# Expert layers two and four: output products turned round and made in three fp32r passes, first input products moved ahead of the gates

## The diff under test

`flip` is set for layers two and four. There the output product has the weights stationary and all 448 tokens moving, in three fp32r passes for each half of the width (six matmuls a chunk), so the sums stand in PSUM with the channels on the partitions. ScalarE makes the high parts of the down weights (128x256) and of the activations (128x448), VectorE the low parts, in rings of three; down(c) stands behind hidden(c+2). At the end of the layer the sums are copied to SBUF, turned back by eight float32 transposes, and added to x in two halves. The weights' ring is released by the casts, no longer by the output product. The input products of chunks 0 and 1 stand ahead of the gates' transposes on TensorE; only the gates' own matmul stays behind them; that holds for layer one as well, which is not gated and has one chunk. Layer three keeps its order. A memset of the activations falls away.

```diff
-        a = sb("a", [128, 2, TOK], F32)
+        a = sb("a", [128, 2, B * S if flip else TOK], F32)
         HID = WID - D
         if not low:
 
             hTp = sb("hTp", [128, 2, KC, TOK], F32R)
             wp = sb("wp", [128, 2, 2, HID], F32R)
+        if flip:
+            wdp = sb("wdp", [128, ABUF, 2, D], F32R)
+            ap = sb("ap", [128, ABUF, 2, B * S], F32R)
...
-        psy = st.enter_context(nc.psum_tensor(tag + "psy", [128, NT, D], F32))
-        logits = psw[:, 0, 0, 0:NT * ER].rearrange("p (t e) -> p t e", t=NT)
-        gps = psw[0:3 * G, 1, 0, 0:TOK // 2].bitcast(BF16)
+        psy = st.enter_context(nc.psum_tensor(tag + "psy", [128, KC, 512] if flip else [128, NT, D], F32))
+        logits = psw[:, 0, 2, 0:NT * ER].rearrange("p (t e) -> p t e", t=NT)
+        gps = psw[0:3 * G, 1, 2, 0:TOK // 2].bitcast(BF16)
...
-                    sp.wait_ge(sig["ex_down"].sem, sig["ex_down"].at(c - RING + 1))
+                    last_read = sig["ex_cast"] if flip else sig["ex_down"]
+                    sp.wait_ge(last_read.sem, last_read.at(c - RING + 1))
...
-            dve.memset(a[:, :, :], 0.0).then_inc(sig["ex_consts"].sem, 1)
+            if not flip:
+                dve.memset(a[:, :, :], 0.0).then_inc(sig["ex_consts"].sem, 1)
...
-                if c >= 2:
+                if c >= 2 and not flip:
                     dve.wait_ge(sig["ex_down"].sem, sig["ex_down"].at(c - 1))
                 src = hid if gated else sg
-                dve.tensor_tensor(tok(a[:, c % 2, :]), src[:, c % 2, :].rearrange("p (b s) -> p b s", s=S),
+                out = a[:, c % 2, :].rearrange("p (b s) -> p b s", s=S) if flip else tok(a[:, c % 2, :])
+                dve.tensor_tensor(out, src[:, c % 2, :].rearrange("p (b s) -> p b s", s=S),
                                   psw[:, c % 2, 2, 0:B * S].rearrange("p (b s) -> p b s", s=S),
                                   ALU.mult).then_inc(sig["ex_act"].sem, 1)
                 w_lo(c + 2)
+                if flip:
+                    dve.wait_ge(sig["copied"].sem, sig["copied"].at(c + 1))
+                    dve.tensor_tensor(wdp[:, c % ABUF, 1, :], w[:, c % RING, HID:WID], wdp[:, c % ABUF, 0, :], ALU.subtract)
+                    dve.tensor_tensor(ap[:, c % ABUF, 1, :], a[:, c % 2, :], ap[:, c % ABUF, 0, :], ALU.subtract)\
+                       .then_inc(sig["ex_cast"].sem, 1)
             dve.wait_ge(sig["ex_down"].sem, sig["ex_down"].at(chunks))
-            dve.tensor_tensor(core.x[:, :, :], psy[:, :, :], core.x[:, :, :], ALU.add).then_inc(sig["ex_used"].sem, 1)
+            if not flip:
+                dve.tensor_tensor(core.x[:, :, :], psy[:, :, :], core.x[:, :, :], ALU.add).then_inc(sig["ex_used"].sem, 1)
+            else:
+                dve.tensor_copy(tok(core.hT[:, 0, :]), psy[:, 0, 0:B * S].rearrange("p (b s) -> p b s", s=S))\
+                   .then_inc(sig["hT_ready"].sem, 1)
+                for g in range(2):
+                    dve.wait_ge(sig["turned"].sem, sig["turned"].at(g + 1))
+                    xs = core.x[:, 2 * g:2 * g + 2, :].rearrange("p t d -> p (t d)")
+                    dve.tensor_tensor(xs, psw[:, 0, g, :], xs, ALU.add).then_inc(sig["ex_used"].sem, 1)
...
+                if flip:
+                    if c >= ABUF:
+                        act.wait_ge(sig["ex_down"].sem, sig["ex_down"].at(c - ABUF + 1))
+                    act.activation(wdp[:, c % ABUF, 0, :], w[:, c % RING, HID:WID], ACT.Copy)
+                    act.wait_ge(sig["ex_act"].sem, sig["ex_act"].at(c + 1))
+                    act.activation(ap[:, c % ABUF, 0, :], a[:, c % 2, :], ACT.Copy).then_inc(sig["copied"].sem, 1)
+            if flip:
+                act.wait_ge(sig["ex_down"].sem, sig["ex_down"].at(chunks))
+                act.activation(tok(core.hT[:, 1, :]), psy[:, 1, 0:B * S].rearrange("p (b s) -> p b s", s=S), ACT.Copy)\
+                   .then_inc(sig["hT_ready"].sem, 1)
...
-            pe.wait_ge(sig["ex_parts"].sem, sig["ex_parts"].at(1))
-            for t in range(NT):
-                last = pe.transpose(gps[:, t * 128:(t + 1) * 128],
-                                    parts[:, t, :, :].rearrange("p n g -> p (n g)"), core.ident_b[:, :])
-            last.then_inc(sig["ex_gatesT"].sem, 1)
-            pe.wait_ge(sig["ex_consts"].sem, sig["ex_consts"].at(2))
-
-            def hidden(c):
+            def hidden_of(c):
                 loaded(pe, c)
-                if c == 0:
-                    pe.wait_ge(sig["ex_gates"].sem, sig["ex_gates"].at(1))
                 if c >= 2:
                     pe.wait_ge(sig["ex_act"].sem, sig["ex_act"].at(c - 1))
...
+            def gates_of(c):
+                if c == 0:
+                    pe.wait_ge(sig["ex_gates"].sem, sig["ex_gates"].at(1))
                 pe.matmul(psw[:, c % 2, 2, 0:B * S], rep[:, c % RING, :], tok(gT[:, :]),
                           start=True, stop=True).then_inc(sig["ex_hidden"].sem, 1)
 
+            if not low:
+                for c in range(min(2, chunks)):
+                    hidden_of(c)
+            pe.wait_ge(sig["ex_parts"].sem, sig["ex_parts"].at(1))
+            for t in range(NT):
+                last = pe.transpose(gps[:, t * 128:(t + 1) * 128],
+                                    parts[:, t, :, :].rearrange("p n g -> p (n g)"), core.ident_b[:, :])
+            last.then_inc(sig["ex_gatesT"].sem, 1)
+            pe.wait_ge(sig["ex_consts"].sem, sig["ex_consts"].at(2 - flip))
+
+            for c in range(min(2, chunks)):
+                if low:
+                    hidden_of(c)
+                gates_of(c)
+
             def down(c):
+                if flip:
+                    pe.wait_ge(sig["ex_cast"].sem, sig["ex_cast"].at(c + 1))
+                    for m in range(KC):
+                        for x, y in PASSES:
+                            last = pe.matmul(psy[:, m, 0:B * S], wdp[:, c % ABUF, x, m * 128:(m + 1) * 128],
+                                             ap[:, c % ABUF, y, :], start=(c == 0 and (x, y) == PASSES[0]),
+                                             stop=(c == chunks - 1 and (x, y) == PASSES[-1]), skip_group_check=True)
+                    last.then_inc(sig["ex_down"].sem, 1)
+                    return
                 pe.wait_ge(sig["ex_act"].sem, sig["ex_act"].at(c + 1))
...
-            hidden(0)
+            ahead = 2 if flip else 1
             for c in range(chunks):
-                if c + 1 < chunks:
-                    hidden(c + 1)
+                if 2 <= c + ahead < chunks:
+                    hidden_of(c + ahead)
+                    gates_of(c + ahead)
                 down(c)
+            if flip:
+                pe.wait_ge(sig["hT_ready"].sem, sig["hT_ready"].at(2))
+                for t in range(NT):
+                    for m in range(KC):
+                        last = pe.transpose(psw[:, 0, t // 2, (t % 2) * D + m * 128:(t % 2) * D + (m + 1) * 128],
+                                            core.hT[:, m, t * 128:(t + 1) * 128], core.ident[:, :])
+                    if t % 2 == 1:
+                        last.then_inc(sig["turned"].sem, 1)
```

More of the change, by code:

```diff
@@ L361, in stage_experts @@
     RING = 4
-    names = ("ex_logits", "ex_shift", "ex_exp", "ex_parts", "ex_gatesT", "ex_gates", "ex_consts",
+    ABUF = 3
+    flip = gated and not low
+    names = ("copied", "hT_ready", "turned", "ex_logits", "ex_shift", "ex_exp", "ex_parts", "ex_gatesT", "ex_gates", "ex_consts",
              "ex_cast", "ex_hi", "ex_lo", "ex_h_hi", "ex_hidden", "ex_silu", "ex_used", "ex_act", "ex_down", "ex_router_loaded")
@@ L567, in down @@
                 last.then_inc(sig["ex_down"].sem, 1)
-            hidden(0)
+            ahead = 2 if flip else 1
             for c in range(chunks):
-                if c + 1 < chunks:
-                    hidden(c + 1)
+                if 2 <= c + ahead < chunks:
+                    hidden_of(c + ahead)
+                    gates_of(c + ahead)
                 down(c)
+            if flip:
[6 more added lines that the diff above has]
+                        last.then_inc(sig["turned"].sem, 1)
     two = 1 + (shared == "sigmoid")
     for n, k in (("ex_logits", 1), ("ex_shift", two), ("ex_exp", two), ("ex_parts", 1), ("ex_gatesT", 1),
-                 ("ex_gates", 1), ("ex_consts", 2), ("ex_hi", chunks * (not low)), ("ex_lo", chunks * (not low)),
-                 ("ex_h_hi", 1 - low), ("ex_cast", chunks * low), ("ex_hidden", chunks),
-                 ("ex_silu", chunks), ("ex_used", 1), ("ex_act", chunks), ("ex_down", chunks),
+                 ("ex_gates", 1), ("ex_consts", 2 - flip), ("ex_hi", chunks * (not low)), ("ex_lo", chunks * (not low)),
+                 ("ex_h_hi", 1 - low), ("ex_cast", chunks * (low or flip)), ("copied", chunks * flip), ("hT_ready", 2 * flip), ("turned", 2 * flip), ("ex_hidden", chunks),
+                 ("ex_silu", chunks), ("ex_used", 1 + flip), ("ex_act", chunks), ("ex_down", chunks),
                  ("ex_router_loaded", 32)):
```

## The program it belongs to

```python
h = hidden_states.reshape(-1, 256)                  # 448 tokens
logits = h @ router_w.T                             # 16 experts
probs = softmax(logits)
top_vals, top_idx = top_k(probs, 4)
top_vals = top_vals / max(top_vals.sum(-1), 1e-9)
comb = zeros((N, 16)).at[arange(N)[:, None], top_idx].add(top_vals)
g = einsum('nh,ehi->eni', h, w_gate)                # i = 176
u = einsum('nh,ehi->eni', h, w_up)
y = einsum('eni,eih->enh', silu(g) * u, w_down)
routed = einsum('enh,ne->nh', y, comb)
shared = silu(h @ sh_gate) * (h @ sh_up) @ sh_down  # 704 wide
out = routed + sigmoid(h @ sh_gate_w) * shared
```

## Where the time went without the edit

| what | value |
|---|---|
| median of 3 runs | 2782.13 us (2778.09 to 2784.78) |
| profiled execution, its span | 2777.89 us, 2776.1 us |
| TensorE busy over the span | 88% |
| layer two: router's first matmul to the add into x | 216.41 to 369.16 us |
| layer four: the same | 2665.41 to 2769.89 us |
| granted clock of TensorE, layer two, 226 to 238 us | 0.50 |
| the same, 240 to 242 us and 260 to 340 us | 1.00 |
| layer four, 2676 to 2686 us; 2688 to 2692 us | 0.50; 1.00 |
| TensorE busy, 260 to 340 us and 2690 to 2768 us | 80.00 of 80 us, 77.98 of 78 us |
| VectorE busy in the same stretches | 31.36 and 30.14 us |
| ScalarE busy in the same stretches | 18.32 and 17.24 us |
| VectorE multiply 128x448 (L491, L495); weights' low part 128x512 (L432) | 0.62; 0.68 us |
| ScalarE silu 128x448 (L522); weights' high part 128x512 (L508) | 0.55; 0.62 us |
| last router matmul ends, low part of chunk 0 ready, layer two | 220.0, 220.1 us |
| eight 128x128 float32 transposes at the next norm (L175); copy 128x512 out of PSUM (L163) | 2.30 us; 0.69 us |

### Its profile

How to read it: one execution, slowest core, us unless ns; L and a number is a source line. 1 busy time by engine, 2 the same in 40 slices (tenths; PEclk the granted TensorE clock), 3 DMA queues, 4 the chain that set the end, 5 groups by cost and what they waited for, 6 DMA issues and landing times. The chain is left out here.

```text
span 2776.1 us, 40770 instructions
## 1 busy us (share of the span) xinstructions
PE 2451.1 (88%) x15041; PEld 1558.2 (56%) x15041; DVE 1886.2 (68%) x3196; ACT 1329.5 (48%) x1854; POOL 1058.7 (38%) x673
## 2 busy tenths in 40 slices
PE   6587979949999999999999985769999999999878
PEld 2345858835444444444444423348778778877657
DVE  2324359968888888888888824666866766676443
ACT  0112225511777777777777770334444444444211
POOL 0000017722667676777767670131331232133000
PEclk9697989965999999999999996879999999999989
DMA  9372216788243524364352002010000000000012
GB/s 285 82 178 67 88 39 199 215 174 107 40 63 54 66 40 63 48 78 57 47 70 30 31 27 72 13 51 6 19 24 18 9 21 24 6 18 13 31 44 72
DMA packets 183144, 179.72 MB, mean 65 GB/s; under 512 B 110905, under 2 KB 163240, under 8 KB 179647
## 3 DMA queue, kind: packets, MB, share of 16 engines
q1 hardware_dynamic: 182986, 177.61, 30.4%
HBM read 134.58 MB, written 42.42 MB: 64 GB/s over the span
## 5 line engine op out<-in xcount | busy, mean ns | idle before, releaser
L1279 DVE TENSOR_REDUCE qa_rmax<-qa_pa 128x1 f32<-128x500 f32 x1344 | 823.0, 673 | 142.7 <-PE qa_pa L1181 140.4
L1323 ACT ACTIVATE qa_e<-qa_pb,qa_lnb 125x896 f32<-125x896 f32 x768 | 732.7, 1006 | 231.7 <-PE qa_pb L1213 230.6
L1151 POOL CAST qa_r<-qa_e 125x1792 f16<-125x1792 f32 x384 | 646.7, 1688 | 326.4 <-ACT qa_e L1323 325.0
L1181 PE MATMUL qa_pa<-k_operand,q_operand 48*128 48x500 f32 x1536 | 538.1, 459 | 50.5 <-DMA k_operand<-k_dram 26.9
L1181 PEld LDWEIGHTS qa_pa<-k_operand,q_operand 48*128 48x128 f32 x1536 | 259.4, 196 | 355.5 <-DVE qa_rmax L1279 297.0
L1213 PE MATMUL qa_pb<-q_operand,k_operand 50*125 50x448 f32 x1536 | 401.7, 409 | 4.3 <-ACT qa_e L1323 4.2
L1225 PE MATMUL qa_pv<-qa_e,qa_ones 125*32 125x448 f32 x3072 | 371.3, 555 | 0.9 <-POOL qa_r L1151 0.9
L1647 PE MATMUL ga_ps<-ga_w,ga_ctp 128*125 128x512 f32 x1152 | 298.3, 405 | 11.9 <-DVE ga_ctp L1785 11.9
L1617 POOL TENSOR_TENSOR ga_rstd<-ga_ss,halfneg 125x4 f32<-125x4 f32 x96 | 96.7, 1007 | 513.3 <-DVE ga_ss L1838 511.5
L1647 PEld LDWEIGHTS ga_ps<-ga_w,ga_ctp 128*125 128x125 f32 x1152 | 207.1, 187 | 60.3 <-issue 16.2
L1213 PEld LDWEIGHTS qa_pb<-q_operand,k_operand 50*125 50x125 f32 x1536 | 194.2, 185 | 40.8 <-ACT qa_e L1323 26.1
(11 more groups left out here) (376 smaller groups left out, 3262.1 us busy)
## 6 DMA issues: line engine op xcount, KB each, us to landing
k_operand<-k_dram SPq DMA_DIRECT2D x192, 187.5 KB, 6.8
k_dram<-kv_kT SPq DMA_DIRECT2D x96, 250.0 KB, 3.2
ctxT<-in_ctxT SPq DMA_DIRECT2D x16, 750.0 KB, 17.3
ga_ct<-in_ctxT SPq DMA_DIRECT2D x32, 375.0 KB, 3.2
m0cN<-in_ctx SPq DMA_DIRECT2D x8, 1344.0 KB
m1cN<-in_ctx SPq DMA_DIRECT2D x8, 1344.0 KB
L1w<-in_L1w SPq DMA_DIRECT2D x28, 384.0 KB
v_dram<-kv_kv SPq DMA_DIRECT2D x24, 448.0 KB
```

The source lines that it names most:

```text
L1151: pool.tensor_copy(r[:, at:at + 4, :], e[:, at:at + 4, :]).then_inc(sem["qa_rounded"], 1)
L1181: last = pe.matmul(pa[:, SLOTS[n % 3], 0:SEG], qop[p:p + PART, hd % QBUF, at:at + 128], kop[p:p + PART, hd % KBUF, u * SEG:(u + 1) * SEG], ...
L1279: dve.tensor_reduce(rmax[:, h // 2 % 2, t, col:col + 1], pa[:, SLOTS[n % 3], 0:SEG], AX.X, ALU.max)\
L1323: act.activation(e[:, at:at + 2, :], pb[0:CH, bank:bank + 2, 0:TQ], ACT.Exp, bias=lnb[0:CH, :])\
```

## A guess before measuring

TensorE was taken as the limit in both layers' loops. Loop 12.2, start 6.6 and layer one 2.4, less 5.6 at the end, gave 15.6 us off 2782.1: 2766.5 us, range 2760 to 2775.

## On the chip

The kernel now needs 0.98% less time.

The changed kernel takes 2752.63 us (median of 4 runs, 2746.81 to 2755.43) beside 2780.11 us for the kernel before (4 runs, 2775.23 to 2784.78). The ratio is 0.9902, 95% interval 0.9879 to 0.9926: 27 us faster, between 21 and 34. The forecast was 2766.5 us, a gain of 15.6 us.

The account below looks back on a forecast made before the run.

Parts of the forecast that it names:

- The step that failed: In the gated layers' loops, six fp32r matmuls at 0.229 us take 1.375 us instead of 1.64, saving 0.265 us a chunk.
- The casts stay off the path: In the loops, added casts bring VectorE to about 3.6 us a chunk and ScalarE to 2.2, under TensorE's 4.4.
- The rival: In the loops, casts in VectorE's queue delay low weight parts: chunk 5.2 us, not 4.68, total 2800 us; chance of slower 0.04.
- The start: Input products in TensorE's idle time before the gates save net 3.3 us a layer, 6.6 us; layer one 2.4 us.
- The end: After the last down, waiting for casts, copy, transposes and half adds cost 2.8 us more a layer, 5.6 us.

## Afterwards

### Why the prediction was right in direction and wrong in size

**The main cause.** The kernel became 27 us faster (interval 21 to 34) where 15.6 were forecast, because the turned three-pass output product saves 0.574 us in each of 46 chunks, 26.4 us, where 0.265 and 12.2 us had been reckoned. With the product alone, and the start as before, the kernel ran 20 us faster (13 to 26), with the chunk period of 4.113 us that the whole change has; with the earlier start alone it ran 9 us faster (4 to 13), with the old period of 4.687.

**The step that failed.** The prediction took the old output product as 1.64 us, from its first record at 302.96 to the first record of the next input product at 304.60, and an fp32r matmul as 2.75 / 12 = 0.229 us. Both terms were off, the first the more. The kernel before, its last two float32 records and the input record behind them (start us, us, engine, line, what):

```profile
304.36 0.59 PE L565 MATMUL L1psy<-L1w,L1a 128*128 128x256 f32 x2
304.60 0.56 PE L555 MATMUL L1psw<-L1hTp,L1wp 128*128 128x448 f32 x1
```

Records of a pipelined TensorE overlap: the last of the eight float32 records began at 304.575, and the input matmul's record begins at 304.603, 0.03 us later, and is 0.555 us long where the others are 0.36 to 0.37. It began to be recorded while the float32 matmul was still passing its columns. By the distance from one start to the next inside a group, a float32 record takes 0.216 us and the first of a group 0.32, so the old product took 0.32 + 7 x 0.216 = 1.83 us. An fp32r matmul of the output product takes 0.203 on average, the first of a group 0.308, so the new one takes 1.324 us in the median chunk. That is 0.507 us saved in the product alone. With the 0.19 us misplaced, the fp32r matmul looked dear and the float32 product cheap, and the two errors added up. Taken at 1.83 and 1.32 us, the same sum would have given 0.51 us a chunk.

**What the time goes by.** With the same turned product made by one float32 matmul a half instead of three fp32r passes the period was 4.460 us: turning round alone gave 0.227 us, and the three passes another 0.347, of which 0.28 is the product itself and 0.07 the input products (see below). Here a float32 matmul stands in the trace as two records, and by its time each record passes its columns twice: 4 matmuls of 256 columns make 8 records of 512 moved columns, 4096 a chunk; 2 matmuls of 448 make 4 records of 896, 3584 a chunk. The six fp32r matmuls move 448 each, 2688. A record of 512 float32 columns took 0.2158 us and one of 896 took 0.376; the input products at the 1.2 GHz level took 0.3734 us for 448. The Trainium skill, page "TensorE: Matmul & The Clock Gate", section "Wait — 56ns, not 53.3ns?", states for back-to-back matmuls N columns / 1.2 GHz at the low clock and N / 2.4 GHz plus about 2.5 ns at the high one. The traces agree for all three of those numbers; for fp32r at the high clock they do not, since 448 columns would be 0.189 us and took 0.200 to 0.207, and the measurement decides.

**The rest of the 0.574.** The other 0.07 us come from the input products, whose instructions did not change: eleven of their twelve steps fell from 0.2067 to 0.200 us, a term that the prediction put at nothing. In the loops they take the short step behind an fp32r output product and the long one behind a float32 one. What stands directly ahead does not settle it, though: behind the gates' bf16 matmul they took 0.2067 in the kernel with the product alone and 0.200 in layer four of the kernel before, and behind the router, once the clock had risen, 0.200 in layer two and 0.2067 in layer four of the same profile of the changed kernel. Why is not shown.

**The casts stay off the path: right.** TensorE was busy 70 of 70 us in the loop with VectorE at 47.70 and ScalarE at 33.09. In a chunk that is 2.80 us of VectorE and 1.94 of ScalarE, where 3.6 and 2.2 had been forecast; the first was sized 0.8 us too high, which did no harm. The rival, a chunk of 5.2 us because the casts hold up the low weight parts, did not come about.

**The start: about right.** Forecast were 3.3 us net for each of layers two and four and 2.4 us for layer one, 9.0 together. Measured with the start alone they were 3.3, 4.7 and 2.7 us, 10.7 together. In the whole change, layer two's 18.25 us less 28 x 0.574 for the loop and plus 2.55 for the end leave 4.7 us for the start, and layer four's two profiles leave 2.7 and 4.8. The clock did fall again, to 0.50, behind the gap, and hidden(2), the third chunk's input products, waited 2.27 us; it began 19.7 us after the router's first matmul, where 20.4 had been worked out and 27.3 were needed before. The slow clock made hidden(2) 1.4 us longer in layer two (3.89 for 2.50 us in the loop) and 2.1 in layer four, where about 2 had been taken.

**The end: right.** Forecast 2.8 us more a layer, measured 2.55 in layer two, and 3.06 and 2.55 in layer four's two profiles: in layer two 0.89 us of waiting for the last casts, then copy, transposes and half adds.

**Not foreseen.** Layer three, whose order is unchanged, took 33.4 to 33.5 us in all four profiles with the earlier start and 32.5 in the two without it. Whether the earlier start causes this, by shifting what comes after it, or it fell so by chance, six profiles do not show. In the profiles of before and of the whole change the difference is its first output product, 2.76 us of records where the clock rose within it (before) and 3.78 where it rose only behind it (changed).

**The sum.** Loop 26.4, starts 7.4 and 9.2 and another 2.7 for layer one, ends minus 5.6 and minus 5.1, and layer three minus 1 make 29.8 and 32.1 us by the two profiles. Both lie in the interval of the timed runs, 21 to 34. In the first of them the span fell by only 22.4 us, as the fourth attention layer took 9.1 us more than in the profile of before.

### What to carry to other kernels

Price a group of pipelined matmuls by the distance between the starts of records inside the group, not from its first record to the first of the next group: where float32 hands over to fp32r that cut was 0.19 us off, more than half of the forecast gain of a chunk. Where TensorE alone sets the time, count moved columns times passes for each orientation of a product (here 4096, 3584 and 2688), and take the time of a column from steps of the same type: 0.42 ns in float32 and 0.45 in fp32r here. The casts for the cheaper form cost the loop nothing here, as VectorE and ScalarE had room, but the last of them are waited for at the end. Input products that need nothing of a router belong under its vector chain, but the gap they leave behind was followed here by a fall of the clock, so part of the gain is given back.

### What the runs showed of the hardware

- Around the gates' bf16 matmul, whose weights have 51 rows, three steps in a row are about 0.10 us longer than the same steps elsewhere. From the last input matmul's start to its own it is 0.29 us for 0.20; from there to the output product 0.289, where bf16 matmuls of 448 columns step at 0.188 in layer three; and the product's first matmul takes 0.308 for 0.203 in fp32r, 0.32 for 0.216 and 0.48 for 0.376 in float32. That is about 0.3 us a chunk, before and after the change alike, an estimated 14 us over 46 chunks; why is not shown. Between float32 and fp32r, and between fp32r groups, no such cost was seen: from the last float32 record to the second input matmul it was 0.421 us, 0.216 and 0.205.
- The same fp32r input matmuls step at 0.200 us in the loops with an fp32r output product and at 0.2067 in those with a float32 one. Over 46 chunks that is about 3.4 us. Outside the loops both steps occur behind the same instructions.
- The clock's rise falls at other moments in otherwise equal stretches: in layer four hidden(2) ran at 1.2 GHz almost to its end (0.3734 us a matmul) in one profile, in layer two only for the most part (mean 0.309). The first of these and the second profile of the same kernel gave 94.53 and 91.94 us for layer four: differences of 1 to 3 us in a layer need no change of the kernel.
